# A four-layer transformer kernel on eight cores: other places for work in the group loop, pair sums on GpSimd, a reordered feed-forward part and a changed start

## The chip, the cores and the metric

The kernel runs on all 8 cores of one Trainium2 chip. Each core has TensorE (PE in the profile), VectorE (DVE), ScalarE (ACT), GpSimd (POOL) and SyncE (SP), whose instructions run in order within an engine and are tied to one another by semaphores. The metric is the device time in microseconds of the slowest core. Cores do not exchange data: every core computes the attention of all 8 groups of sequences, and from the expert choice on only its own 4 sequences.

## What is computed

x is 32 sequences of 32 tokens with 128 features. Cut to what matters here:

```python
# layer 0: attention with normalised queries and keys, then experts
h = ln(x) * ln1_g + ln1_b + silu(t) @ W_ada.T + b_ada         # per sequence t
q, k, v = split(h @ Wqkv.T); q, k = ln(q), ln(k)              # 16 heads of 64
x = x + softmax(q @ k.T / 8) @ v @ Wout.T
gate = softmax(tok @ Wgate.T)                                 # 8 experts
vals, idx = top_k(gate.T, 1024 // 8)                          # each expert takes its 128 best of all 1024 tokens
tok[idx] += w * (gelu(ln(tok[idx]) @ fc1 + b1) @ fc2 + b2)
# layers 1 and 2: four times (two each)
x = x + gate_k * (gelu((ln(x) * (1 + scale_k) + shift_k) @ w1 + b1) @ w2 + b2)
# layer 3: graph attention over the first 20 nodes, both directions of adj [32,32,32,11]
cond = adj.sum(-1); vb = adj @ w_bias + b_bias
self = [x, q] @ W_self.T + b_self
out = x + relu(self + sum over d of gat(self, cond_d > 0, vb_d))
```

The expert choice compares gate values over all 1024 tokens, which is why each core runs the attention of all 8 groups up to the gate logits, but keeps full results for its own group, group 0 in its order.

## The kernel before

A group is 4 sequences, 128 tokens, one tile of 128 partitions. The order of the work is written out by hand, for each engine a list of calls, and semaphores hold producers and consumers together. It has these parts.

**The start** (`normalize_first`, `centre`, `modulate`, PE's list before the loop). Token statistics come from VectorE (`token_stats`), their inverse deviation from GpSimd (`token_rstd`), and GpSimd normalises groups 1 to 7 (`normalize`). The four 512-column parts of the query and key weights are freed of their head mean by VectorE (`centre`, `centre_less`, parts 0 and 2) and GpSimd (parts 1 and 3). PE issues fillers, matmuls whose output nobody reads, ahead of its second transpose. An fp32 matmul of the program is two in the trace, so 7 fillers are 14 rows' worth of instructions.

**The group loop**, `for i in range(G)` on PE, ACT and DVE, is a software pipeline: in pass i the queries and keys of group i are made (`queries_keys`, PE L1020), squared (`square`, ACT L459), summed per head (`square_sum`, DVE L687), turned into 1/deviation by a logarithm and an exponential (`head_log` L465, `head_power` L471, ACT) and applied (`scale_heads`, DVE L695). For group i-1 the heads are transposed (`heads_T`, PE L1034), scaled on the way out (`affine`, ACT L479 and L487; `affine_second`, DVE L710) and multiplied (`scores`, PE L1046). For group i-2 follow the softmax (`maximum`, `less_max`, `exponent`, `denominator` DVE L728, `reciprocal` L733, and `divide` on GpSimd L361), the transpose of the weights (`weights_T`, PE L1069), its copy (`copy_aT`, ACT L498) and the folded value and gate products. The core's own work (values, gate probabilities, own attention output, expert input) lies in between, as `own_first` and `own_second`; it uses the two banks that the heads use too, so PE waits there for ACT's and DVE's copies of them.

**The experts**: comparison of the gate values (DVE L775), counts, 8 experts' matmuls, weighted sums.

**The feed-forward stages**, four in a row on 128 tokens: statistics, ACT's logarithm and exponential, normalise (DVE L922), transpose (PE L1365), scale (DVE L926), first matmul (PE L1369), gelu of one or two chunks (ACT L622), second matmul (PE L1378), gate and add (DVE L938 or L940, then L942). Side products of PE are the stage's gate (`stage_gate`, L1186), its bias row (`stage_bias`, L1194), the shift part of the next stage (`later_share`, L1198, and `shared_first`, L1349) and fillers (`stay_busy`, L1013). ACT's gelu and ACT's logarithm need different tables, so two table loads go into each stage.

**The graph layer** ends the program.

## Time and profile before

| what | us |
|---|---|
| median of three runs (151.84 to 156.12) | 153.45 |
| the profiled execution, own time | 152.63 |
| its span on the slowest core (core 3) | 150.6 |
| spans of the eight cores | 148.5 to 150.6 |
| PE busy (share of the span) | 135.4 (90%) |
| DVE busy | 115.5 (77%) |
| ACT busy | 100.7 (67%) |
| POOL busy | 35.1 (23%) |

The profiled execution's own time is 2.0 above its span. The page's chain that ended last is 41% PE, 24% DVE, 12% issue, 11% ACT and 8% POOL, in more than 400 pieces: no engine bounds the whole. A share of busy time is a mean over parts with different limits, and so the trace has to be read part by part. Each row of a timeline is a run of like instructions: start, length, engine, line, names, shapes, how many, and in brackets how long the engine sat idle before it and what it waited for. The granted clock of TensorE is printed as a share of 2.4 GHz.

### The profile page before, as it was taken

The numbers are of one execution on the slowest core, as the hardware profiler recorded it, in microseconds if no ns is written. First come the engines' busy times: TensorE is split into PE (matmuls) and PEld (weight loads), VectorE is DVE, ScalarE is ACT, GpSimd is POOL, SyncE is SP. The second block draws the span as 40 slices with busy tenths as digits, with TensorE's granted clock in tenths as the row PEclk, the third lists the DMA queues.
The fourth block names the chain that finished last, engine by engine and source line by source line (L and its number), as shares of the span: only waits on it lengthen the run. The fifth ranks groups of instructions, "written<-read, shape, count | busy, mean of one in ns | idle before, by whom it ended". The sixth has DMA issues, their size and how long they took to land.

```text
span 150.6 us, 4833 instructions; the slowest of 8 cores (148.5 to 150.6 us)
## 1 busy us (share of the span) xinstructions
PE 135.4 (90%) x1947; PEld 95.9 (64%) x1947; DVE 115.5 (77%) x258; ACT 100.7 (67%) x212; POOL 35.1 (23%) x58
## 2 busy tenths in 40 slices
PE   7999999889996986979999988977999998999982
PEld 5685787645644663547676667856989566558741
DVE  0694758999999999988799978789987443455583
ACT  3103459597994984975967966589986458676270
POOL 1564301999160070076022200500000000000000
PEclk9999999999999999999999999999999999999999
DMA  4899987300703406103400000000000000000000
GB/s 111 226 308 332 353 288 267 157 9 0 279 4 115 168 4 206 73 7 114 171 4 0 7 4 0 4 0 4 0 4 0 2 4 0 0 0 0 4 0 22
DMA packets 3934, 12.24 MB, mean 81 GB/s; under 512 B 700, under 2 KB 1224, under 8 KB 3784
## 3 DMA queue, kind: packets, MB, share of 16 engines
q1 hardware_dynamic: 3912, 11.93, 23.5%
q8 instruction: 16, 0.26, 0.8%
q14 instruction: 6, 0.05, 0.1%
HBM read 11.86 MB, written 0.07 MB: 79 GB/s over the span
## 4 chain that ended last, share of the span: by engine, by line
PE 41%; DVE 24%; issue 12%; ACT 11%; POOL 8%; DMA 2%; SPq 0%; DVEq 0%; ACTq 0%; POOLq 0%
PE PS_ALL L1020 8%; ACT kT L487 4%; DVE cmp L775 4%; DVE ss L687 3%; PE PS_ALL L1260 3%; PE PS_ALL L1034 3%; DVE qkn L695 3%; PE PS_ALL L1013 3%; POOL x L365 3%; PE PS_ALL L1046 2%; DMA x<-in_x 2%; PE PS_ALL L1247 2%; DVE attnT_own L804 2%; PE PS_ALL L1369 2%; PE PS_ALL L1069 2%
## 5 line engine op out<-in xcount | busy, mean ns | idle before, releaser
L1020 PE MATMUL PS_ALL<-wqk,hT 128*128 128x512 f32 x64 | 32.6, 599 | 0.1
L695 DVE TENSOR_TENSOR qkn<-PS_ALL,rstd 128x512 f32<-128x512 f32 x32 | 21.2, 684 | 4.7 <-ACT rstd L471 4.5
L687 DVE TENSOR_REDUCE ss<-sq 128x8 f32<-128x512 f32 x32 | 21.8, 680 | 2.0 <-ACT sq L459 1.7
L459 ACT ACTIVATE sq<-PS_ALL 128x512 f32<-128x512 f32 x32 | 18.9, 598 | 5.5 <-PE PS_ALL L1020 5.1
L1034 PEld LDWEIGHTS PS_ALL<-early,qkn 128*128 128x128 f32 x128 | 14.3, 142 | 12.6 <-issue 8.8
L1034 PE MATMUL PS_ALL<-early,qkn 128*128 128x128 f32 x128 | 17.8, 276 | 3.8 <-ACT aT L498 3.6
L487 ACT ACTIVATE kT<-PS_ALL,early 64x512 f32<-64x512 f32 x24 | 17.7, 772 | 0.1
L361 POOL TENSOR_TENSOR smx<-smx,rden 128x512 f32<-128x512 f32 x6 | 6.3, 1047 | 39.9 <-DVE rden L733 39.9
L465 ACT ACTIVATE vpe<-ss,eps 128x16 f32<-128x16 f32 x16 | 4.9, 307 | 13.6 <-DVE ss L687 13.5
L479 ACT ACTIVATE qT<-PS_ALL,early 128x512 f32<-128x512 f32 x16 | 11.6, 777 | 0.9 <-PE PS_ALL L1034 0.7
L1020 PEld LDWEIGHTS PS_ALL<-wqk,hT 128*128 128x128 f32 x64 | 10.1, 191 | 3.1 <-issue 2.4
L1046 PEld LDWEIGHTS PS_ALL<-kT,qT 128*32 128x32 f32 x512 | 7.5, 110 | 5.0 <-issue 3.8
L1013 PE MATMUL PS_ALL<-fc,early 128*128 128x512 f32 (+1 forms) x24 | 10.0, 508 | 0.0
L509 ACT ACTIVATE hid<-PS_ALL,early 128x128 f32<-128x128 f32 x32 | 8.7, 370 | 1.9 <-PE PS_ALL L1234 1.8
L1234 PE MATMUL PS_ALL<-gT,fc 128*128 128x128 f32 x64 | 8.9, 282 | 0.4 <-issue 0.4
L1247 PE MATMUL PS_ALL<-fc,hid 128*128 128x128 f32 x64 | 8.6, 279 | 0.5 <-ACT hid L509 0.5
L1046 PE MATMUL PS_ALL<-kT,qT 128*32 128x64 f32 x512 | 8.8, 221 | 0.2 <-ACT kT L487 0.2
L775 DVE TENSOR_TENSOR cmp<-wout_nat,padj 128x1024 bf16<-128x1024 f32 x7 | 8.3, 1218 | 0.0
L1247 PEld LDWEIGHTS PS_ALL<-fc,hid 128*128 128x128 f32 x64 | 7.7, 192 | 0.9 <-issue 0.7
L1234 PEld LDWEIGHTS PS_ALL<-gT,fc 128*128 128x128 f32 x64 | 7.8, 191 | 0.7 <-issue 0.6
L710 DVE TENSOR_SCALAR kT<-PS_ALL,early 64x512 f32<-64x512 f32 x8 | 6.6, 819 | 1.4 <-PE PS_ALL L1034 1.2
L728 DVE TENSOR_REDUCE den<-smx 128x16 f32<-128x512 f32 x8 | 5.5, 683 | 1.3 <-ACT smx L493 1.2
(213 smaller groups left out, 257.5 us busy)
## 6 DMA issues: line engine op xcount, KB each, us to landing
fc<-in_fc SPq DMA_DIRECT2D x8, 512.0 KB, 4.3
mid_sb<-in_mid SPq DMA_DIRECT2D x1, 1666.0 KB, 16.4
wqk<-in_wqk SPq DMA_DIRECT2D x4, 256.0 KB, 5.9
rows_sb<-in_rows SPq DMA_DIRECT2D x1, 774.0 KB, 18.9
mid_sb<-in_ada SPq DMA_DIRECT2D x1, 512.0 KB, 7.4
wout_nat<-in_wout_nat SPq DMA_DIRECT2D x1, 512.0 KB, 9.3
wv_nat<-in_wv_nat SPq DMA_DIRECT2D x1, 512.0 KB, 10.4
wv<-in_wv SPq DMA_DIRECT2D x1, 512.0 KB, 11.4
```

Source lines behind the costliest of these rows:

```text
L459: AC(sq[:, c % 2, :], qk_bank(c), ACT.Square).then_inc(sq_done, 1)
L479: AC(qT[:, rs, :], heads_bank(g, r).rearrange("p (r t) -> p r t", r=4), ACT.Identity, scale=col("qn_g"), bias=col("qn_b")).then_inc(t_copi ...
L487: last = AC(kT[hs, rs, :, par, :], heads_bank(g, r)[hs, :].rearrange("p (r b t) -> p r b t", r=4, t=N), ACT.Identity, scale=col("kn_g")[hs ...
L687: V.tensor_reduce(ss[:, 8 * c:8 * (c + 1)], sq[:, c % 2, :].rearrange("p (h d) -> p h d", d=HD), AX.X, ALU.add).then_inc(ss_done, 1)
L695: V.tensor_tensor(heads(qkn[:, cs]), heads(qk_bank(c)), over(rstd[:, 8 * c:8 * (c + 1)], 8, HD), ALU.mult).then_inc(qkn_done, 1)
L775: V.tensor_tensor(cmp[:, g, :, :], own_p[:, :, :], over(padj[:, g, :], E, P) if g else ordered[:, :, :], ALU.is_lt).then_inc(cmp_done, 1)
L1013: M(out[:, 0:width], ident, fc1[:, 0, 0:width], start=True, stop=True, skip_group_check=True)
L1020: M(qk_bank(c), hT[:, P * g:P * (g + 1)], wqk[:, CH * c:CH * (c + 1)], start=True, stop=True).then_inc(qk_mm, 1)
L1034: last = TR(heads_bank(g, r)[:, P * j:P * (j + 1)], qkn[:, CH * r + P * j:CH * r + P * (j + 1)], ident)
L1046: last = M(S0[bs, :].rearrange("p (u r m) -> p u r m", u=2, m=N)[:, :, r, :], qT[:, r, bs], kT[:, r, b, :, :], start=True, stop=True)
L1234: last = M(hid_bank(e)[:, P * c:P * (c + 1)], fc1[:, e, P * c:P * (c + 1)], gT[:, :], start=True, stop=True)
L1247: last = M(out_of(e), hid[:, e % NHID, c, :], fc2[:, e, c, :], start=(c == 0), stop=(c == DC - 1))
```

## The change

It has these parts; the line numbers of the changed kernel run 13 to 27 higher.

- Start: the tokens of groups 0 to 2 come in two transfers (group 0 alone, then groups 1 and 2 behind the first quarter of the weights). VectorE takes the statistics of group 0 alone, modulates group 0 before it centres weight part 0, and takes the statistics of groups 1 and 2 after that. GpSimd clears `kT` at the beginning and `attnT_own` ahead of the last statistics, and normalises groups 1 and 2 together. PE issues 3 fillers where it issued 7. The statistics of groups 3 to 7 come earlier in pass 1.
- Loop: for groups 1 to 5 GpSimd adds the two halves of each head's 32 exponentials, and the two halves of that sum (`halve`), and VectorE sums 8 values where it summed 32; `denominator` and `reciprocal` stand after `affine_second` and `square_sum(g, 1)`. PE's `own_first` follows `queries_keys(g, 3)`. ACT's `copy_aT` stands ahead of `head_log(g, 1)` and `square(g, 3)` ahead of `own_first`. The four blocks of `own_blocks` go 2, 1, 1 into passes 3, 4, 5 (before: 2, 2). The last two steps of `gate_probs(0)` are gone, since nobody reads their result.
- Adjacency sums (`cond`, `amask`, `vb`) move out of pass 5 into feed-forward stages 0 and 1.
- Feed-forward: PE's gate, bias and share products of a stage stand before the stage's transpose and no longer between the first and the second matmul; the fillers before the transpose fall from 2 x 512 columns to none in stage 0 and from 512 to 256 columns in the others; two pairs of graph offsets go between the first and the second matmul of stages 2 and 3.
- Graph layer: PE multiplies by `vT` ahead of `qWnz`; one of ACT's four value copies goes to DVE, and DVE's copy of `wT` goes ahead of its sums.

```diff
             sp.dma_start(early[:, :], T["early"]).then_inc(d_early, 16)
-            sp.dma_start(x[:, 0:AHEAD, :], T["x0"]).then_inc(d_x0, 16)
+            sp.dma_start(x[:, 0, :], T["x0"]).then_inc(d_x0, 16)
             for c in range(4):
+                if c == 1:
+                    sp.dma_start(x[:, 1:AHEAD, :], T["x1"]).then_inc(d_x1, 16)
                 sp.dma_start(wqk[:, CH * c:CH * (c + 1)], T["wqk"][c]).then_inc(d_wqk[c], 16)
...
+            def halve(g):
+
+                pool.wait_ge(exp_done, g + 1)
+                halves, whole = half_sums, by_head(smx[:, :])
+                PT(halves, whole[:, :, 0:16], whole[:, :, 16:32], ALU.add).then_inc(half_done, 1)
+                pool.wait_ge(half_done, 2 * g - 1)
+                PT(halves[:, :, 0:8], halves[:, :, 0:8], halves[:, :, 8:16], ALU.add).then_inc(half_done, 1)
+
             def divide(g):
...
+                if g in POOLED:
+                    halve(g)
                 pool.wait_ge(rden_done, g + 1)
...
             token_rstd(0)
-            normalize(1)
+            nc.gpsimd.memset(kT[:, :, :, :, :], 0.0).then_inc(own_zero, 1)
             token_rstd(1)
-            normalize(2)
+            for g in range(1, AHEAD):
+                normalize(g)
             for c in (1, 3):
...
                 PT(w, w, wmean[:, 8 * c:8 * (c + 1)].unsqueeze(2).to_broadcast([P, 8, HD]), ALU.subtract).then_inc(wc_done[c % 2], 1)
-            nc.gpsimd.memset(kT[:, :, :, :, :], 0.0).then_inc(own_zero, 1)
+            nc.gpsimd.memset(attnT_own[:, :, :], 0.0).then_inc(own_zero, 1)
             token_rstd(2)
...
                 normalize(g)
-            nc.gpsimd.memset(attnT_own[:, :, :], 0.0).then_inc(own_zero, 1)
             nc.gpsimd.memset(gw[:, :, :, :], 0.0).then_inc(gzero, 1)
...
                 square(g, 2)
+                square(g, 3)
                 own_first(i)
-                square(g, 3)
-                head_log(g, 1)
                 if g2 >= 0:
                     copy_aT(g2)
+                head_log(g, 1)
                 if i in (3, 6):
...
             def denominator(g):
-                dve.wait_ge(exp_done, g + 1)
-                V.tensor_reduce(den[:, :], by_head(smx[:, :]), AX.X, ALU.add).then_inc(den_done, 1)
+                if g in POOLED:
+                    dve.wait_ge(half_done, 2 * g)
+                else:
+                    dve.wait_ge(exp_done, g + 1)
+                V.tensor_reduce(den[:, :], half_sums[:, :, 0:8] if g in POOLED else by_head(smx[:, :]), AX.X, ALU.add).then_inc(den_done, 1)
...
             normalize_first()
-            token_stats(range(*STATS[1]))
-            centre(0)
-            centre_less(0)
             dve.wait_ge(shift_mm, 1)
...
             modulate(0)
+            centre(0)
+            centre_less(0)
+            dve.wait_ge(d_x1, 16)
+            token_stats(range(*STATS[1]))
             centre(1)
...
                     modulate(i + 1)
+                if i == 1:
+                    dve.wait_ge(d_x, 16)
+                    token_stats(range(*STATS[2]))
                 if i == 7:
...
                 if i == 4:
-                    gate_probs(0)
-                if i == 5:
-                    dve.wait_ge(adj_done, 2)
-                    V.tensor_reduce(cond[:, :], adjf[:, :].rearrange("p (k l) -> p k l", l=L), AX.X, ALU.add).then_inc(cond_done, 1)
-                    V.tensor_reduce(vb[:, :], adjw[:, :].rearrange("p (k l) -> p k l", l=L), AX.X, ALU.add).then_inc(vb_done, 1)
-                    dve.wait_ge(cond_done, 1)
-                    V.tensor_scalar(amask[:, :], cond[:, :], 0.0, None, ALU.is_gt).then_inc(amask_done, 1)
+                    gate_probs(0, range(3))
+                if g1 >= 0:
+                    affine_second(g1)
+                square_sum(g, 1)
                 if g2 >= 0:
...
                     reciprocal(g2)
-                if g1 >= 0:
-                    affine_second(g1)
-                square_sum(g, 1)
-                if i == 1:
-                    dve.wait_ge(d_x, 16)
-                    token_stats(range(*STATS[2]))
-                if i in (3, 4):
-                    own_blocks((2 * i - 6, 2 * i - 5))
+                if i in (3, 4, 5):
+                    own_blocks({3: (0, 1), 4: (2,), 5: (3,)}[i])
                 if g2 >= 0:
...
                     V.tensor_copy(qW[:, :], QW).then_inc(qW_done, 1)
+                if k == 0:
+                    dve.wait_ge(adj_done, 2)
+                    V.tensor_reduce(cond[:, :], adjf[:, :].rearrange("p (k l) -> p k l", l=L), AX.X, ALU.add).then_inc(cond_done, 1)
+                    dve.wait_ge(cond_done, 1)
+                    V.tensor_scalar(amask[:, :], cond[:, :], 0.0, None, ALU.is_gt).then_inc(amask_done, 1)
+                if k == 1:
+                    V.tensor_reduce(vb[:, :], adjw[:, :].rearrange("p (k l) -> p k l", l=L), AX.X, ALU.add).then_inc(vb_done, 1)
                 dve.wait_ge(f_2, k + 1)
...
             transpose_h(0)
-            for _ in range(7):
+            for _ in range(3):
                 M(S1[:, 0:2 * P].rearrange("p (r t) -> p r t", t=P), ident, ident.unsqueeze(1).to_broadcast([P, 2, P]), start=True, stop=True)
...
                     folded_values(g2)
+                queries_keys(g, 3)
                 own_first(i)
-                queries_keys(g, 3)
                 if i == 0:
...
                     M(stage_bank(k, c)[:, 0:P], mid(f"f1w{k}", c), fh[:, :], start=False, stop=True).then_inc(f_1, 1)
-                stage_gate(k)
-                stage_bias(k)
-                if k < 3:
-                    later_share(k + 1)
-                else:
-                    M(QW, cond_tok[:, :, :].rearrange("p b t -> p (b t)"), mid("wsq"), start=True, stop=True).then_inc(qw_mm, 1)
+                if k == 2:
+                    graph_offsets(0)
+                if k == 3:
+                    graph_offsets(1)
                 for c in range(CHUNKS[k]):
...
                 last.then_inc(f_2, 1)
-                if k > 0:
-                    graph_offsets((0, 1, 3)[k - 1])
-                if k + 1 < 4:
-                    shared_first(k + 1)
-                    stay_busy(bank(k % 2), 1)
-                else:
+                if k == 3:
                     pe.wait_ge(gadd_done, 4)
                     graph_offsets(2)
+                    graph_offsets(3)
+                    break
+                shared_first(k + 1)
+                stage_gate(k + 1)
+                if k < 2:
+                    later_share(k + 2)
+                else:
+                    M(QW, cond_tok[:, :, :].rearrange("p b t -> p (b t)"), mid("wsq"), start=True, stop=True).then_inc(qw_mm, 1)
+                stage_bias(k + 1)
+                stay_busy(bank(k % 2), 1, 2 * P)
...
             stay_busy(bank(1), 1, 2 * P)
+            pe.wait_ge(vT_done, 1)
+            M(X[:, 0:P], mid("wsv"), vT[:, :], start=True, stop=False)
             pe.wait_ge(qWnz_done, 1)
-            M(X[:, 0:P], qWnz[:, :], ident, start=True, stop=False)
-            pe.wait_ge(vT_done, 1)
-            M(X[:, 0:P], mid("wsv"), vT[:, :], start=False, stop=True).then_inc(self_mm, 1)
+            M(X[:, 0:P], qWnz[:, :], ident, start=False, stop=True).then_inc(self_mm, 1)
             M(bank(2)[:, P:2 * P], vT[:, :], mid("wsv"), start=True, stop=True).then_inc(own_f, 1)
```

Three places of the order. The first is GpSimd's list at the start, from the first statistics to the last normalisation (`vpe` and `rstd` are the inverse deviation, `x<-x,mv,rstd` a group normalised). Before:

```order
L353 TENSOR_SCALAR vpe<-mv 128x2
L355 TENSOR_TENSOR rstd<-vpe,neghalf 128x2
L365 TENSOR_SCALAR x<-x,mv,rstd 128x128
L353 TENSOR_SCALAR vpe<-mv 128x1
L355 TENSOR_TENSOR rstd<-vpe,neghalf 128x1
L365 TENSOR_SCALAR x<-x,mv,rstd 128x128
L374 TENSOR_TENSOR wqk<-wqk,wmean 128x512 x2
L375 MEMSET kT 128x2048
L353 TENSOR_SCALAR vpe<-mv 128x5
L355 TENSOR_TENSOR rstd<-vpe,neghalf 128x5
L365 TENSOR_SCALAR x<-x,mv,rstd 128x128 x5
L379 MEMSET attnT_own 128x2048
```

Now:

```order
L357 TENSOR_SCALAR vpe<-mv 128x1
L359 TENSOR_TENSOR rstd<-vpe,neghalf 128x1
L382 MEMSET kT 128x2048
L357 TENSOR_SCALAR vpe<-mv 128x2
L359 TENSOR_TENSOR rstd<-vpe,neghalf 128x2
L379 TENSOR_SCALAR x<-x,mv,rstd 128x128 x2
L389 TENSOR_TENSOR wqk<-wqk,wmean 128x512 x2
L390 MEMSET attnT_own 128x2048
L357 TENSOR_SCALAR vpe<-mv 128x5
L359 TENSOR_TENSOR rstd<-vpe,neghalf 128x5
L379 TENSOR_SCALAR x<-x,mv,rstd 128x128 x5
L394 MEMSET gw 128x1024
```

The first normalisation, which PE's second transpose waits for, stood behind the first `rstd`; now it stands behind the statistics of groups 1 and 2, while the two clearings have moved ahead.

The second is ACT's list from the end of pass 3 into pass 4 (`sq` are squares, `aT` the transposed attention weights of group 1, `vpe` and `rstd` the deviation of group 3's keys). Before:

```order
L471 ACTIVATE rstd<-vpe 128x16
L459 ACTIVATE sq<-PS_ALL 128x512
L517 COPY v_own<-PS_ALL 128x512
L459 ACTIVATE sq<-PS_ALL 128x512
L465 ACTIVATE vpe<-ss,eps 128x16
L498 COPY aT<-PS_ALL 128x512
L503 ACTIVATE gsub<-gsub 128x8
L471 ACTIVATE rstd<-vpe 128x16
L459 ACTIVATE sq<-PS_ALL 128x512
L479 ACTIVATE qT<-PS_ALL,early 128x512 x2
L493 ACTIVATE smx<-smx 128x512
```

Now:

```order
L485 ACTIVATE rstd<-vpe 128x16
L473 ACTIVATE sq<-PS_ALL 128x512 x2
L531 COPY v_own<-PS_ALL 128x512
L512 COPY aT<-PS_ALL 128x512
L479 ACTIVATE vpe<-ss,eps 128x16
L517 ACTIVATE gsub<-gsub 128x8
L485 ACTIVATE rstd<-vpe 128x16
L473 ACTIVATE sq<-PS_ALL 128x512
L493 ACTIVATE qT<-PS_ALL,early 128x512 x2
L507 ACTIVATE smx<-smx 128x512
```

The copy of `aT` was behind `vpe`, which needs DVE's last square sum; it is ahead of it now, and both squares are ahead of the copy of `v_own`.

The third is PE's list in feed-forward stage 1 (`fxn` is transposed, `gT` and `fhid` are multiplied). Before:

```order
L1349 MATMUL PS_ALL<-tokens_of,share 128x128 x2
L1013 MATMUL PS_ALL<-fc,early 128x512
L1365 MATMUL PS_ALL<-early,fxn 128x128
L1013 MATMUL PS_ALL<-fc,early 128x256
L1369 MATMUL PS_ALL<-gT,mid_sb 128x128 x2
L1186 MATMUL PS_ALL<-mid_sb,silu_tok 128x128
L1194 MATMUL PS_ALL<-rows_sb,early 128x128
L1198 MATMUL PS_ALL<-mid_sb,shift 4x128
L1378 MATMUL PS_ALL<-mid_sb,fhid 128x128 x2
```

Now:

```order
L1371 MATMUL PS_ALL<-tokens_of,share 128x128 x2
L1208 MATMUL PS_ALL<-mid_sb,silu_tok 128x128
L1220 MATMUL PS_ALL<-mid_sb,shift 4x128
L1216 MATMUL PS_ALL<-rows_sb,early 128x128
L1034 MATMUL PS_ALL<-fc,early 128x256
L1389 MATMUL PS_ALL<-early,fxn 128x128
L1034 MATMUL PS_ALL<-fc,early 128x256
L1393 MATMUL PS_ALL<-gT,mid_sb 128x128 x2
L1400 MATMUL PS_ALL<-mid_sb,fhid 128x128 x2
```

Three products that stood between the first and the second matmul of the stage stand ahead of its transpose, where a filler of 512 columns is now one of 256.

## Rows read from the trace of the kernel before

**Rows 1.** Which cores are slowest: core, span, mean granted clock
```profile
core 0: 148.8 us, clock 0.998
core 3: 150.6 us, clock 0.999
```

**Rows 2.** Core 3 in stretches: length, busy (count) of PE, PEld, DVE, ACT, POOL; clock, DMA
```profile
46.70:57.63 10.93, 9.03 (x175) 5.90 (x174) 10.54 (x23) 8.13 (x17) 2.80 (x7) 1.00 0.27 99
57.63:70.50 12.87, 10.59 (x199) 6.73 (x198) 12.24 (x23) 9.22 (x20) 5.04 (x4) 1.00 0.27 90
```

**Rows 3.** Timeline (start, length, what; [idle before]), PE of core 3, start
```profile
6.85 4.89 PE L1260 MATMUL PS_ALL<-early 128*128 128x256 f32 x14
11.69 1.02 PE L1020 MATMUL PS_ALL<-wqk,hT 128*128 128x512 f32 x2
```

**Rows 4.** Timeline of PE, core 0, the start
```profile
6.85 3.19 PE L1260 MATMUL PS_ALL<-early 128*128 128x256 f32 x14
```

**Rows 5.** Timeline of core 3, the start: statistics, GpSimd
```profile
4.26 0.48 DVE L655 BATCH_NORM_STATS2 st<-x 128x6 f32<-128x128 f32 x2 [4.26 <-DMA x<-in_x]
6.26 0.86 POOL L365 TENSOR_SCALAR x<-x,mv,rstd 128x128 f32<-128x128 f32 x1
```

**Rows 6.** Timeline of core 3, end of pass 3 and pass 4
```profile
48.11 0.31 ACT L465 ACTIVATE vpe<-ss,eps 128x16 f32<-128x16 f32 x1 [2.16 <-DVE ss L687]
48.32 0.57 ACT L498 COPY aT<-PS_ALL 128x512 f32<-128x512 f32 x1
49.03 1.06 PE L1034 MATMUL PS_ALL<-early,qkn 128*128 128x128 f32 x8 [1.31 <-ACT aT L498]
```

**Rows 7.** Groups by shape, DVE: busy, mean ns, idle before
```profile
L728 DVE TENSOR_REDUCE den<-smx 128x16 f32<-128x512 f32 x8 | 5.5, 683 | 1.3 <-ACT smx L493 1.2
L804 DVE STREAM_TRANSPOSE attnT_own<-attn_own 32x512 f32<-32x512 f32 x4 | 2.8, 700 | 0.1
L833 DVE TENSOR_REDUCE cond<-adjf 128x40 f32<-128x440 f32 x1 | 0.6, 600 | 0.0
```

**Rows 8.** Timeline, a DVE sum over 128 columns
```profile
138.07 0.29 DVE L946 TENSOR_REDUCE nzs<-x 128x1 f32<-128x128 f32 x1
```

**Rows 9.** Groups of instructions by shape, GpSimd
```profile
L361 POOL TENSOR_TENSOR smx<-smx,rden 128x512 f32<-128x512 f32 x6 | 6.3, 1047 | 39.9 <-DVE rden L733 39.9
L406 POOL TENSOR_TENSOR rows_sb<-rows_sb 128x128 f32<-128x128 f32 x1 | 0.5, 455 | 0.1
```

**Rows 10.** Timeline of core 3, pass 5
```profile
65.62 1.09 PE L1212 MATMUL PS_ALL<-attnT_own,v_own 128*64 128x128 f32 x16 [0.89 <-ACT kT L487]
```

**Rows 11.** Timeline of core 3, feed-forward stages 0, 1 and 3
```profile
118.93 0.34 DVE L922 TENSOR_SCALAR fxn<-x,fmv,frstd 128x128 f32<-128x128 f32 x1 [0.60 <-ACT frstd L617]
119.78 0.27 PE L1365 MATMUL PS_ALL<-early,fxn 128*128 128x128 f32 x1
120.97 0.63 ACT L622 ACTIVATE fhid<-PS_ALL,early 128x128 f32<-128x128 f32 x2 [0.77 <-PE PS_ALL L1369]
122.80 0.35 DVE L938 SCALAR_TENSOR_TENSOR ft<-PS_ALL,maskf,gates 128x128 f32<-128x128 f32 x1 [0.23 <-PE PS_ALL L1378]
126.32 0.63 ACT L622 ACTIVATE fhid<-PS_ALL,early 128x128 f32<-128x128 f32 x2 [0.43 <-PE PS_ALL L1369]
127.89 0.29 DVE L940 TENSOR_TENSOR ft<-PS_ALL,gates 128x128 f32<-128x128 f32 x1 [0.36 <-PE PS_ALL L1378]
136.77 0.61 PE L1378 MATMUL PS_ALL<-mid_sb,fhid 128*128 128x128 f32 x4
137.41 0.29 DVE L940 TENSOR_TENSOR ft<-PS_ALL,gates 128x128 f32<-128x128 f32 x1 [0.15 <-PE PS_ALL L1378]
```

**Rows 12.** Timeline of core 3, GpSimd and DVE at the same time
```profile
95.26 1.05 POOL L361 TENSOR_TENSOR smx<-smx,rden 128x512 f32<-128x512 f32 x1 [9.08 <-DVE rden L733]
95.83 0.51 DVE L759 TENSOR_TENSOR prob<-gsub,grden 128x24 f32<-128x24 f32 x1
104.01 0.18 DVE L759 TENSOR_TENSOR prob<-gsub,grden 128x24 f32<-128x24 f32 x1
```

## What the change will do to the time

> **What bounds the kernel now.** I read the spans by core first, then the busy time in stretches, then the timeline of the stretches where PE is idle, the groups by shape for durations, and the chain of waits to see who is late.
>
> The slowest core is core 3, and it is 1.8 us behind core 0 at the same granted clock [rows 1]. The start shows why. The same 14 fillers take 4.89 us on core 3 and 3.19 on core 0 [rows 3, 4]: 3.19 is 0.22 each and a tail, and the 1.70 more is eight of them at twice that. So TensorE ran at the 1.2 GHz level on core 3 into the fillers and at 2.4 on core 0, though the clock column prints full level for both. The slowest core is thus one that came to full rate late, and a term at the start counts if it holds for such a core.
>
> In the loop the passes with little own work are full of PE work. Two are not: from 46.70 PE is busy 9.03 of 10.93 us, and from 57.63, 10.59 of 12.87, while DVE has 10.54 and 12.24 [rows 2]. The timeline says what they wait for. ACT sat idle 2.16 until DVE's last square sum, took the logarithm, and only then copied aT, for which PE had waited 1.31 [rows 6]. In pass 5 PE waited 0.89 for ACT's kT before the own attention product, with the fourth query and key product queued behind it [rows 10]. In both passes DVE runs almost without a break, so its own list is the next limit.
>
> In the feed-forward stages nothing is full; each is one chain through DVE, ACT and PE. There, the first result after ACT's second gelu chunk comes late: chunk end 121.60, then ft at 122.80; in stage 1 126.95 and 127.89 [rows 11].
>
> **Start, +0.1 us.** Group 0's transfer is a third of the old one, so its statistics begin before the 4.26 of now [rows 5]; I take 3.85, between the end of the transfer ahead of it and 4.26. The first transpose is held by the fillers in front of it and gains some 0.6 us. It buys nothing: PE's second transpose stands ahead of the first query and key product, and needs GpSimd's first normalisation. That ended at 7.12 [rows 5]. Now DVE does modulation (0.35), centring (0.65 and 0.69) and then two statistics (0.7, as now) and is done at about 8.95; GpSimd adds 1.2 for the deviation and 0.86 for one group [rows 5], so 11.1. The first product starts at 11.3, not 11.69 on core 3. GpSimd then has a second group (0.8) and weight part 1 (1.05 for this shape [rows 9]), ready at 13.0, and PE's second product was at 12.98. Gain and loss cancel on core 3: +0.1. On core 0, which had it at 11.27, it is a loss of 1.7 us and core 0 becomes as slow as core 3. The added transfer costs SyncE some 0.4 us of issue for each later transfer; none was late. Half a microsecond to and fro stays open, if DVE and GpSimd hold each other up.
>
> **Start, clock, +1.5 us.** With 3 fillers PE ends them at about 7.5 (full rate) or 8.8 (half), and is idle until 11.1. On core 3 PE was busy all this time and was at half rate through eight of fourteen fillers [rows 3]. With less work it can only get there later. What half rate costs: a product pair of 512 columns takes 0.86 at full and 1.71 at half rate. Four pairs and the filler pair between them are 3.9 us at full rate, and 3.9 more at half; with the small products some 4.5. But 1.6 us of the first pass is waiting for weight part 1 and comes off. So 0 to 4; I take 1.5, as two of the four pairs at half rate, since the two that follow part 1 run back to back. The slowest of eight cores counts, which speaks against 0.
>
> The Trainium skill (TensorE: Matmul & The Clock Gate, Part 1, "What's actually happening") says that the throttled state is the default and activity releases it. By that rule a cut in fillers is a cost in any case, and the sum would keep this term; a reading of the granted clock column alone would have it at 0. By that rule, the fillers of core 3 agree: 4.89 against 3.19 us.
>
> **Loop, -2.2 us.** I walk the square sum that ends a pass, since ACT's next logarithm waits for it.
> - Pass 3: DVE is the limit. It loses 0.39 (den: 0.68 over 512 columns [rows 7], 0.29 over 128 [rows 8]). -0.4.
> - Pass 4: den 0.39, one transpose of 0.70 [rows 7] and two dropped gate steps of 0.2 less on DVE are 1.5. aT is copied before the logarithm: PE's 1.31 goes, and 0.57 of ACT work leaves the path to rstd [rows 6]. Behind it ACT's kT copies and DVE are late next. -1.3 more.
> - Pass 5: the adjacency sums (0.60 twice, 0.2) and 0.39 leave DVE, 0.70 comes in: -1.1 on DVE. PE's fourth product fills the 0.89 [rows 10]. But ACT's kT copies then hold the next rstd. -0.3 more.
> - Passes 6, 7 and the end: PE's stall for aT at the end of the loop goes. -0.2.
>
> Bounds: all idle PE time in the two passes, 1.90 + 2.28 = 4.2 [rows 2], and 0.4, pass 3 alone.
>
> What carries the halving is GpSimd. A 256-column addition lies between 0.45 (128) and 1.05 (512) [rows 9]; I take 0.65, and 0.45 for the second, with gaps 1.2 after the exponential. DVE's in-order den is reached 1.2 to 2.2 after it, because affine and a square sum now stand between. So it is hidden, by 0 to 1 us. At 1.05 each, 0.9 of DVE waiting shows in two or three passes, with the scaling of the next heads queued behind; ACT's kT copies cover half. Weights are needed by PE a microsecond after the division ends, so the later division costs nothing.
>
> The earlier statistics and clearings free GpSimd in pass 2 by some 2 us, and PE's waits there go, but ACT and DVE hold that pass; I cost it at 0.
>
> **Feed-forward, -2.2 us.** Stage 0: fxn is ready at 119.27 and its transpose runs at 119.78, behind the fillers [rows 11]. Gate, share and bias, 1.0 us, end before fxn: -0.4. Then each second matmul: four L1378 to ft take 0.64 (136.77 to 137.41 [rows 11]); two of them can go before the second chunk, so ft comes 0.48 after the chunk's end, with 0.05 for the signal. It comes after 1.20, 0.94 and, in stage 3, 0.65: -0.72, -0.46, -0.17, and stage 2, with one chunk, is like stage 1: -0.46. With the 0.4 that makes -2.2. The cover: the three products, up to 1.0 and a filler of 0.43, lie in the 2.2 us in which DVE and ACT make fxn, and the graph offsets (0.44) beside the gelu. The cond sum (0.60 [rows 7]) and amask follow gate and share on DVE and end 0.2 before the second matmul; if they were late, stage 0 pays at most 0.6. GpSimd's offset follows in stages 1 and 2, before its first use.
>
> **Graph layer, 0.** The self product gains 0.2; at the end DVE copies wT before two sums of 0.48, and loses 0.1 to 0.2.
>
> **Sum.** The profiled execution took 152.63 with a span of 150.6. 152.63 + 0.1 + 1.5 - 2.2 - 2.2 = 149.8. Its time is 0.8 under the median of the three runs; the median of the changed kernel may be higher by as much.
>
> **Rivals.**
> - *No price for the clock*: every core is at full rate when the first product starts, as six of eight were after the old fillers. 152.63 + 0.1 - 4.4 = 148.3.
> - *The loop keeps its length*: each stall that is taken from aT and the own products returns as a wait for kT or rstd. For it: ACT and DVE are within 1 us of PE in pass 4. Against it: DVE itself loses 1.5 and 1.1. Only 0.2 of 2.2 comes: 151.8.
> - *GpSimd and DVE in each other's way*. prob with 24 columns took 0.51 and ended with the addition on GpSimd at 96.3, where its fellow took 0.18 [rows 12]. Now GpSimd adds during prob of group 0 and normalises while DVE centres. 0.5 + 0.9: 151.2. The Trainium skill (SBUF — State Buffer, "Who interferes with whom") has a DVE instruction with two SBUF inputs wait for a GpSimd one that reads SBUF. By that rule the trace agrees, 0.51 against 0.18, and only these places are touched, since scaling reads PSUM.
> - *Slower*: half rate lasts beyond the first pass. Then the small products and the next pass's 11 us of PE work pay too. It decides where half rate lasts past about 19 us (4.4 us given back); lasting to 23 it costs 7.7: 155.9. Against it: no stretch after 10.3 us ran at half rate in the trace, and PE is busy from 13 on.
>
> **Chances.** Forecast 0.44, no price for the clock 0.28, loop keeps its length 0.14, GpSimd and DVE 0.08, slower 0.06. The first takes 148.9 to 150.9. The range goes from the second case's 148.3 less 0.9 for a longer loop gain, 147.4, to 152.6, over the third and fourth. Two per cent is about what a measurement tells from no change: under 150.4 it is faster. All of the second case, half of the first and some of the noise in the rest make 0.53; slower than 156.5 needs the last case or two together, 0.05; the rest is 0.42.
>
> **What would show it.** PE L1020's first start near 11.3 on all cores, its pairs 1.71 apart on the slowest; L1034 in pass 4 without a wait for aT; passes 4 and 5 together near 22 us; DVE den of 0.29 without idle time before it; ft 0.5 after the second chunk and stages of 4.3 to 4.6 us. The forecast fails if the first product starts under 10, if den waits for GpSimd, if passes 4 and 5 still take 23.8, or if cores differ as much as now.

## The result, and the profile after

The changed kernel takes 148.84 us (median of four runs, 147.96 to 149.2), and the kernel before, on the same chip, 153.14. The ratio is 0.9725, with a 95% interval of 0.969 to 0.976: faster by 2.75%. The forecast was 149.8, in a range of 147.4 to 152.6. In some executions of these kernels the cores of one die are slower, at a lower clock, and the ratios leave those executions out.

The profiled execution took 148.89, with a span of 147.0 on core 0. Three rows of the spans by core [rows 1]:

```profile
core 0: 147.0 us, clock 0.965
core 1: 144.8 us, clock 0.995
...
core 3: 145.3 us, clock 1.000
```

The cores differ by as much as before (2.2 us for 2.1), but now the clock column shows why. From the page, three of the groups, by line, engine, operation and shapes, with busy us and mean ns, then the idle time ahead of them:

```profile
L1055 PE MATMUL PS_ALL<-early,qkn 128*128 128x128 f32 x128 | 18.3, 277 | 1.5 <-ACT wout_nat L545 0.6
...
L479 ACT ACTIVATE vpe<-ss,eps 128x16 f32<-128x16 f32 x16 | 4.9, 308 | 5.9 <-DVE ss L701 5.6
...
L365 POOL TENSOR_TENSOR sc<-smx 128x256 f32<-128x256 f32 x5 | 3.7, 731 | 18.2 <-ACT smx L507 18.2
```

The first two of them before the change:

```profile
L1034 PE MATMUL PS_ALL<-early,qkn 128*128 128x128 f32 x128 | 17.8, 276 | 3.8 <-ACT aT L498 3.6
...
L465 ACT ACTIVATE vpe<-ss,eps 128x16 f32<-128x16 f32 x16 | 4.9, 307 | 13.6 <-DVE ss L687 13.5
```

PE's head transposes (L1055) waited 3.8 in the whole program, 3.6 of it for aT, and wait 1.5 now, for other things; ACT's logarithm (L479) waits 5.9 for DVE's square sums where it waited 13.6. GpSimd's first addition takes 731 ns; 650 had been taken. DVE's five halved sums wait 0.1 in all, here on core 3:

```profile
L745 DVE TENSOR_REDUCE den<-sc 128x16 f32<-128x128 f32 x5 | 1.4, 278 | 0.1
```

Where the time went is read best from one event that every pass has, the start of its last square sum on DVE, L701 (L687 before). In passes 3 and 4 on core 3 it starts at 47.59 and 57.04, so pass 4 is 9.45 long. Read so, from the timelines of core 3, the program before and after is, in us (the stages go from one bn_stats of a feed-forward stage to the next, the last to the sum nzs):

| | before | after | difference |
|---|---|---|---|
| start, to the end of pass 0 | 17.78 | 18.95 (core 0: 20.50) | +1.17 (+2.72) |
| pass 1 | 10.15 | 10.15 (core 0: 10.40) | 0 (+0.25) |
| pass 2 | 8.99 | 8.79 | -0.20 |
| passes 3, 4, 5 | 10.49, 10.99, 10.29 | 9.69, 9.45, 8.99 | -0.80, -1.54, -1.30 |
| passes 6, 7 | 11.10, 9.30 | 11.45, 8.69 | +0.35, -0.61 |
| end of loop and experts | 28.74 | 28.41 | -0.33 |
| stages 0 to 3 | 5.70, 5.02, 4.79, 4.74 | 4.67, 4.67, 4.41, 4.67 | -1.03, -0.35, -0.38, -0.07 |
| graph layer | 12.49 | 12.26 | -0.23 |

From pass 2 on all eight cores have these lengths within 0.04. Only the start differs. Behind the start the change gives 6.5 us; the slowest core loses 2.97 of it at the start and in pass 1. Passes 4 and 5 between these events, as stretches of core 3 in the form of [rows 2], before and then after:

```profile
47.41:58.40 10.99, 9.09 (x174) 5.91 (x173) 10.60 (x24) 8.13 (x17) 2.80 (x7) 1.00 0.31 105
58.40:68.69 10.29, 8.01 (x175) 5.10 (x174) 9.70 (x20) 8.39 (x17) 3.63 (x4) 1.00 0.24 95
```

```profile
47.59:57.04 9.45, 8.89 (x173) 5.94 (x173) 9.16 (x20) 8.16 (x18) 3.83 (x9) 1.00 0.35 117
57.04:66.03 8.99, 8.30 (x176) 5.18 (x174) 8.76 (x17) 7.90 (x16) 3.93 (x7) 1.00 0.30 111
```

DVE was the fullest engine of both and still is. PE was idle for 1.90 and 2.28 in them and is idle for 0.56 and 0.69.

**The start after.** The chain of waits on core 3 names it, in order of time (start, us, what):

```profile
5.33 1.80 DVE xn L676
...
8.67 0.69 DVE wqk L695
...
9.36 0.40 DVE st L669 x2
...
11.16 1.83 POOL x L379 x2
```

The normalisation of group 0 took 1.80 us, and 0.35 in the kernel before. The timelines of DVE and GpSimd on core 0 show what ran beside it:

```profile
5.44 1.79 DVE L676 TENSOR_SCALAR xn<-x,mv,rstd 128x128 f32<-128x128 f32 x1 [0.38 <-POOL rstd L359]
5.70 1.53 DVE L805 TENSOR_SCALAR shiftb<-PS_ALL,early 128x32 f32<-128x32 f32 x1
```

```profile
5.35 1.80 POOL L382 MEMSET kT<- 128x2048 f32 x1
```

GpSimd began its clearing of kT 0.09 earlier, and both end within 0.08 of each other. PE waited 1.71 for xn, and then 2.13 more for GpSimd's normalisation of group 1 (core 0):

```profile
7.29 0.33 PE L1029 MATMUL PS_ALL<-early,xn 128*128 128x128 f32 x1 [1.71 <-DVE xn L676]
7.46 2.39 PE L1282 MATMUL PS_ALL<-early 128*128 128x256 f32 x6
11.98 0.47 PE L1029 MATMUL PS_ALL<-early,x 128*128 128x128 f32 x1 [2.13 <-POOL x L379]
12.25 1.91 PE L1041 MATMUL PS_ALL<-wqk,hT 128*128 128x512 f32 x2
...
14.81 4.37 PE L1041 MATMUL PS_ALL<-wqk,hT 128*128 128x512 f32 x6
```

The same on core 3:

```profile
7.44 2.77 PE L1282 MATMUL PS_ALL<-early 128*128 128x256 f32 x6
12.01 0.34 PE L1029 MATMUL PS_ALL<-early,x 128*128 128x128 f32 x1 [1.80 <-POOL x L379]
...
14.05 2.84 PE L1041 MATMUL PS_ALL<-wqk,hT 128*128 128x512 f32 x6 [0.41 <-POOL wqk L389]
```

Six products take 4.37 on core 0 and 2.84 on core 3. From core 0's busy time in stretches (the number behind the brackets of POOL is the granted clock):

```profile
7.00:8.00 1.00, 0.71 (x4) 0.61 (x5) 0.58 (x4) 0.00 (x0) 0.16 (x1) 0.92 0.85 266
...
16.00:17.00 1.00, 1.00 (x2) 0.34 (x2) 0.00 (x0) 0.24 (x1) 1.00 (x2) 0.50 0.99 315
```

Five of eight cores (0, 2, 5, 6, 7) ran some products of pass 0 at the 1.2 GHz level; they had run fillers at 2.4 GHz (core 0 two of its six, the others all) and had stood idle ahead of them or behind them. Cores 1, 3 and 4 ran all six fillers at half rate, and none of their products.

### The profile page after: what moved, and what is told of

Read it like the earlier page. It is cut to its first block, busy times and chain, and to the rows that moved or that the text cites. A ratio compares the mean times of both kernels' runs of the same rounds, so it can differ in the third digit from the quotient of the medians.

```text
span 147.0 us, 4820 instructions; the slowest of 8 cores (144.8 to 147.0 us)
## 1 busy us (share of the span) xinstructions
PE 132.9 (90%) x1935; PEld 94.2 (64%) x1935; DVE 113.5 (77%) x257; ACT 100.6 (68%) x211; POOL 41.2 (28%) x68
## 4 chain that ended last, share of the span: by engine, by line
PE 47%; DVE 26%; issue 11%; ACT 10%; DMA 2%; POOL 2%; SPq 0%; DVEq 0%; ACTq 0%; POOLq 0%
PE PS_ALL L1041 12%; PE PS_ALL L1055 5%; DVE cmp L792 4%; DVE qkn L709 4%; ACT kT L501 4%; DVE ss L701 4%; PE PS_ALL L1067 3%; PE PS_ALL L1034 2%; PE PS_ALL L1269 2%; DMA x<-in_x 2%; PE PS_ALL L1400 2%; PE PS_ALL L1090 2%; ACT sq L473 2%; PE PS_ALL L1234 1%; PE PS_ALL L1393 1%
## 5 line engine op out<-in xcount | busy, mean ns | idle before, releaser
L1041 PE MATMUL PS_ALL<-wqk,hT 128*128 128x512 f32 x64 | 35.5, 646 | 0.0
L701 DVE TENSOR_REDUCE ss<-sq 128x8 f32<-128x512 f32 x32 | 21.7, 679 | 4.1 <-ACT sq L473 3.9
L473 ACT ACTIVATE sq<-PS_ALL 128x512 f32<-128x512 f32 x32 | 18.3, 594 | 6.0 <-PE PS_ALL L1041 5.7
L1055 PEld LDWEIGHTS PS_ALL<-early,qkn 128*128 128x128 f32 x128 | 14.3, 142 | 10.5 <-DVE qkn L709 5.7
L1055 PE MATMUL PS_ALL<-early,qkn 128*128 128x128 f32 x128 | 18.3, 277 | 1.5 <-ACT wout_nat L545 0.6
L1041 PEld LDWEIGHTS PS_ALL<-wqk,hT 128*128 128x128 f32 x64 | 11.1, 208 | 2.9 <-issue 2.5
L512 ACT COPY aT<-PS_ALL 128x512 f32<-128x512 f32 x8 | 4.7, 592 | 6.4 <-PE PS_ALL L1090 6.3
L479 ACT ACTIVATE vpe<-ss,eps 128x16 f32<-128x16 f32 x16 | 4.9, 308 | 5.9 <-DVE ss L701 5.6
L365 POOL TENSOR_TENSOR sc<-smx 128x256 f32<-128x256 f32 x5 | 3.7, 731 | 18.2 <-ACT smx L507 18.2
```

Source lines behind the costliest of these rows:

```text
L473: AC(sq[:, c % 2, :], qk_bank(c), ACT.Square).then_inc(sq_done, 1)
L701: V.tensor_reduce(ss[:, 8 * c:8 * (c + 1)], sq[:, c % 2, :].rearrange("p (h d) -> p h d", d=HD), AX.X, ALU.add).then_inc(ss_done, 1)
L1041: M(qk_bank(c), hT[:, P * g:P * (g + 1)], wqk[:, CH * c:CH * (c + 1)], start=True, stop=True).then_inc(qk_mm, 1)
L1055: last = TR(heads_bank(g, r)[:, P * j:P * (j + 1)], qkn[:, CH * r + P * j:CH * r + P * (j + 1)], ident)
```

## The experiments

All runs but one (four fillers on the kernel before) are on the changed kernel, with one part of it changed or two parts together. The changed kernel itself was timed in one set, and the runs in three later ones, on three chips, each beside the kernel before, whose medians there were 153.07, 152.85 and 152.31 (153.14 in the first). So a difference of times between sets is good to some tenths only, and the ratio to the kernel before (0.9725 for the changed kernel) compares better. Pass lengths are from one profiled execution of each run, where they agree across cores as above; the first pass differs between cores and executions, and a time also holds the accident of which core loses most in it, so the later passes are the finer measure.

### The clearing of kT behind the weight parts

```diff
             token_rstd(0)
-            nc.gpsimd.memset(kT[:, :, :, :, :], 0.0).then_inc(own_zero, 1)
...
+            nc.gpsimd.memset(kT[:, :, :, :, :], 0.0).then_inc(own_zero, 1)
             nc.gpsimd.memset(attnT_own[:, :, :], 0.0).then_inc(own_zero, 1)
             token_rstd(2)
```

> The changed kernel, with GpSimd's clearing of kT put back behind the two weight parts, where it stood before. In the trace of the changed kernel DVE's normalisation of group 0 (L676) took 1.80 us, where it took 0.35 before the change, and ended with that clearing (1.80 us on GpSimd). Theory: the two hold each other up, and the clearing costs the start 1.45 us less the 0.1 to 0.2 for which something else was late. Then L676 takes 0.35 here, the first transpose runs near 6.0 (7.3), and GpSimd's first two normalisations and the first query and key product come 1.3 earlier, at 10.4 to 10.9 (11.7 to 12.25): 148.8 - 1.3 = 147.5. Rival: the clearing, now in GpSimd's way ahead of the third deviation, holds up the normalisations of groups 3 to 7 or DVE in pass 1, and the gain goes there: 148.5 to 149. The clock: with 3 fillers PE is idle for as long as before (2.4 to 3.4 us), so the cores that fell to half rate fall again.

147.77 us, ratio 0.9653 (0.963 to 0.968). Of core 0, DVE and then GpSimd:

```profile
5.34 0.35 DVE L676 TENSOR_SCALAR xn<-x,mv,rstd 128x128 f32<-128x128 f32 x1 [0.38 <-POOL rstd L359]
5.61 0.30 DVE L805 TENSOR_SCALAR shiftb<-PS_ALL,early 128x32 f32<-128x32 f32 x1
```

```profile
9.72 1.58 POOL L379 TENSOR_SCALAR x<-x,mv,rstd 128x128 f32<-128x128 f32 x2
```

1.44 us come off L676 and 1.41 off the start of GpSimd's normalisations (11.13 before). The slowest first pass ends at 19.29 and not 20.50, and those of the two cores without a half-rate product at 17.31 and 17.90, where the changed kernel's three stood at 18.55 to 19.02. So the clearing cost 1.1 to 1.2 us. In its new place (from 13.56) the clearing overlaps a square sum of DVE (from 15.18, still 0.69), which it does not slow. The clock still falls: six cores ran some of their eight product matmuls at half rate, cores 3 and 5 the first five.

### Seven fillers, alone and with that

```diff
-            for _ in range(3):
+            for _ in range(7):
```

> The changed kernel with 7 fillers instead of 3. In its trace cores 0, 2, 5, 6 and 7 show a granted clock of 0.5 in part of the first pass, and core 0, the slowest, is 2.2 us behind core 1, which shows none. Theory: the idle time of 2.4 to 3.4 us after the fillers brings the clock down; with 14 matmuls instead of 6 PE is idle for 0.5 to 1.8 us, no core falls, and the slowest core ends the first pass near 19.0 (20.50 now): 148.8 - 1.5 = 147.3. Rival 1: the clock falls whatever stands there: 148.8. Rival 2: on a core that runs its fillers at half rate they take 6 us, end at 13.4 and put off the first product by 1.4: 149.5 to 150.2.

148.04 us, ratio 0.970 (0.965 to 0.975). No product runs at half rate on any core, and the slowest first pass ends at 19.19. On four cores 6 or 8 of the fillers ran at half rate, as here on core 3:

```profile
7.55 4.87 PE L1282 MATMUL PS_ALL<-early 128*128 128x256 f32 x14
12.26 0.27 PE L1029 MATMUL PS_ALL<-early,x 128*128 128x128 f32 x1
```

They end when the other operand arrives, and cost at most 0.3. So the fall of the clock in the first pass of the changed kernel was due to the missing fillers. In the first passes it is worth 1.3 us, in the medians 0.8, and the intervals of the two ratios overlap, so the time alone does not show it. The rest goes at the end of the program: from nzs on this run takes 12.7 to 13.2 and the changed kernel 12.2 to 12.3, all of it behind the issue of the output's transfer (see the old start below).

> Both edits: the clearing of kT behind the weight parts, and 7 fillers. If both theories hold the gains add: 148.8 - 1.3 - 1.5 = 146.0, and the first product starts at 10.4 to 10.9 on all cores with the clock at full rate. If the clock doesn't hang on the fillers, 147.5. If half-rate fillers are late for the second transpose (from 6.0, 14 of them end at 12), 147 to 148.

147.17 us, ratio 0.964 (0.958 to 0.970): 1.2 more than expected of both, 0.3 to 0.8 of it at the end of the program again. In the profile seven cores end their first pass between 17.46 and 18.09. Before the change the two late cores stood at 17.67 and 17.78, but the other six at 15.76 to 16.57. Core 5 ends it at 20.34. Its DVE waited for weight part 0:

```profile
8.49 0.69 DVE L690 TENSOR_REDUCE wmean<-wqk 128x8 f32<-128x512 f32 x1 [1.77 <-DMA wqk<-in_wqk]
...
9.82 0.48 DVE L669 BATCH_NORM_STATS2 st<-x 128x6 f32<-128x128 f32 x2
```

In the new order the statistics of groups 1 and 2 stand behind that transfer; in the old one they stood ahead of it. PE was idle for 3.20 between fillers and second transpose, and in spite of the 7 fillers the first two product matmuls then ran at half rate. This core is 2.2 us later for both. It is no single case: in three of the ten profiled executions with the new start one core waits 1.7 us or more there, longest in the run with the own work's old places, on core 1, whose first pass ended at 23.35:

```profile
11.35 0.69 DVE L690 TENSOR_REDUCE wmean<-wqk 128x8 f32<-128x512 f32 x1 [3.61 <-DMA wqk<-in_wqk]
```

In the four profiled executions with the old start no core waited longer than 0.66. Whether the new order of transfers brings the late ones about, or only makes them dearer, is open.

### The old start on the changed kernel, with 7 and with 4 fillers

The transfers, the statistics in pairs, GpSimd's and DVE's lists up to the first pass, all as before the change.

> The changed kernel with the whole start of the kernel before: three groups of x in one transfer, statistics of two groups first, GpSimd's order and DVE's order of before up to the first pass, 7 fillers. The loop, the feed-forward stages and the graph layer stay changed. Theory: the parts are independent, and the new start costs 2.7 us on the slowest core (the first pass's last square sum at 17.78 before the change and 20.50 after): 148.8 - 2.7 = 146.1. Rival: the loop takes back what the start loses, since later passes wait for the normalisations of groups 3 to 7 on GpSimd: 147.5 to 148.5. For the prediction's own terms: it had put the start at +1.6 and the rest at -4.4, which would give 148.2 minus 0.8 here.

147.05 us, ratio 0.961 (0.958 to 0.964). First passes end at 15.66 to 16.28, and at 18.16 on core 5, where fillers were late:

```profile
7.25 4.87 PE L1279 MATMUL PS_ALL<-early 128*128 128x256 f32 x14
```

By the profiles the new start costs 2.6 us (20.50 against 18.16, and 0.25 in pass 1), by the medians 1.8; passes 1 to 7 are the same with either (save for 0.1 in pass 6 on one core). What is missing lies again behind the output's issue. The DMA view of the last 5 us of core 3, this run:

```profile
q8 instruction: 1, 0.02, 1.0%
...
out<-x SPq DMA_DIRECT2D x1, 64.0 KB, 2.3
```

A block of instructions is fetched there, and the output needs 2.3 us to land. Now with 4 fillers.

```diff
-            for _ in range(7):
+            for _ in range(4):
```

> The start of the kernel before, on the changed loop and feed-forward stages, with 4 fillers (8 matmuls) instead of 7 (14). In the run with 7 the second transpose stood behind the last filler on all cores, with GpSimd's first normalisation done 2.8 us earlier; and the one core (5) that ran its first 8 fillers at half rate ended its first pass at 18.16, the others at 15.7 to 16.3. Theory: what the fillers need to do is done after 8 at half rate; with 4 the core that comes late starts its first product 1.3 us earlier, near 10.7, at full rate, and a core at full rate starts it when DVE's modulation of group 0 ends, near 9.0. Slowest first pass 16.8: 147.05 - 1.3 = 145.7. Rival 1: with 4 fillers the clock falls in the first products, as with 3 fillers in the changed start: 147 to 148.5. Rival 2: the first pass then waits for weight part 1 (ready at 11.0), and gains 0.3 at most on cores at full rate, but all of it on the late ones: 146 to 146.7.

144.78 us, ratio 0.945 (0.942 to 0.948), with all spans between 142.1 and 143.0. This is the fastest kernel of the study, 4.1 us under the changed one by the medians and 4.2 by the ratios. Core 1, one of three where the fillers ran at half rate:

```profile
6.89 3.62 PE L1279 MATMUL PS_ALL<-early 128*128 128x256 f32 x8
10.30 0.40 PE L1026 MATMUL PS_ALL<-early,x 128*128 128x128 f32 x1
...
11.88 2.84 PE L1038 MATMUL PS_ALL<-wqk,hT 128*128 128x512 f32 x6
```

The products are at full rate on all cores. The slowest first pass moved from 18.16 to 16.79, by 1.4 where 1.3 was expected. The other 0.7 or so is the output, in the same view of core 3, where no instruction is fetched now:

```profile
out<-x SPq DMA_DIRECT2D x1, 64.0 KB, 1.6
```

All three runs of the changed kernel with 7 fillers have 16 fetched blocks on that queue in the page and a late output; those with 3 or 4 have 15. The kernel before has 16 as well, but its output lands in 1.6, so there the last fetch doesn't meet it. In the three runs the last fetch starts at most 0.2 ahead of the output's issue (0.5 behind it on one core), and 0.9 to 1.0 ahead of it in the kernel before. That the fetch delays the output is read from the coincidence; no run moved it by itself.

### Four fillers on the kernel before

> The kernel before the change with 4 fillers instead of 7, nothing else. With 4 fillers on the old start the changed kernel was 2.3 us faster than with 7 (144.78 against 147.05). Theory: this is a matter of the start alone, so it is worth as much here: the second transpose stands behind 8 matmuls and not 14, a core with 8 fillers at half rate starts its first product at 10.5 and not 11.7, and 153.1 becomes 151.0 to 151.8. Rival: the clock of some cores falls here in the first pass, whose length differs not at all (10.15), and the time stays at 153 or rises.

153.06 us, ratio 1.004 (0.999 to 1.010): nothing. All first passes end by 16.29, yet core 0 has a span of 150.4 where the others have 149.0, since its pass 2 took 10.36 and not 8.99. Its timeline of PE, then its clock in stretches:

```profile
26.71 0.33 PE L1008 MATMUL PS_ALL<-early,x 128*128 128x128 f32 x1 [0.55 <-POOL x L365]
26.87 1.84 PE L1020 MATMUL PS_ALL<-wqk,hT 128*128 128x512 f32 x2
```

```profile
26.00:28.00 2.00, 1.45 (x15) 0.67 (x4) 1.97 (x4) 0.68 (x3) 2.00 (x3) 0.74 0.73 305
28.00:30.00 2.00, 2.00 (x8) 1.48 (x7) 2.00 (x5) 0.99 (x2) 2.00 (x4) 0.50 0.25 90
```

PE waited 0.55 for GpSimd's normalisation of group 3, and the clock was down behind it. All cores have that wait here and in the kernel before (0.54 to 0.56). The changed kernel has none, nor has it with the old start:

```profile
26.58 0.33 PE L1026 MATMUL PS_ALL<-early,x 128*128 128x128 f32 x1
```

There the clearing of kT stands in its old place, so it is not what makes the difference; what remains at this place is that the statistics of groups 3 to 7 come earlier (GpSimd begins group 3 at 22.45 on core 0, and here at 25.86). The stall in pass 2 is the likely reason that 4 fillers gain on the one kernel and not on the other, but no run moved the statistics alone. The four fillers are not all of it either: in executions of the kernel before, with 7, some cores have a granted clock of 0.985 to 0.987 and spans of about 150 too, and no trace shows where it fell.

### The loop and the feed-forward part, undone piece by piece

Pass lengths and the way from the last pass to the first stage, core 3, in us:

| run | pass 3 | 4 | 5 | 6 | 7 | to stage 0 | sum against changed |
|---|---|---|---|---|---|---|---|
| changed kernel | 9.69 | 9.45 | 8.99 | 11.45 | 8.69 | 28.41 | |
| no halving | 10.09 | 9.85 | 9.39 | 11.45 | 8.69 | 28.41 | +1.20 |
| logarithm ahead of aT | 9.82 | 10.03 | 9.45 | 11.32 | 9.29 | 28.76 | +1.99 |
| own product and its copy first | 9.69 | 9.45 | 9.80 | 11.34 | 9.05 | 28.42 | +1.07 |
| own work's old places | 9.69 | 10.19 | 9.42 | 10.87 | 8.69 | 28.41 | +0.59 |

On core 3 the four sums make 4.85, more than the 4.43 that the loop and its end gained, so the parts overlap.

```diff
-POOLED = range(1, G - 2)
+POOLED = range(0)
```

> The changed kernel with no denominator halved on GpSimd: DVE adds 512 columns again in all passes (0.68 instead of 0.28). Affine copies and a square sum still stand ahead of it. Read pass by pass (from the last square sum of one pass to that of the next; in the changed kernel 10.15, 8.80, 9.69, 9.45, 8.99, 11.45, 8.69 us for passes 1 to 7). Theory, as predicted: DVE is the limit of passes 3 to 5 and each gets 0.4 longer, the others nothing: 148.8 + 1.2 = 150.0. Rival 1: only pass 3, where DVE was full: 149.2. Rival 2: every halved pass: 150.8. Rival 3: GpSimd's additions hold DVE up, and without them nothing is lost: 148.8.

149.44 us, ratio 0.977 (0.973 to 0.980). The passes say exactly what the theory said: 0.40 in each of passes 3, 4 and 5, nothing elsewhere. The time is 0.6 longer and not 1.2; the slowest first pass ended at 19.82 in this profile, against 20.50.

```diff
+                head_log(g, 1)
                 if g2 >= 0:
                     copy_aT(g2)
-                head_log(g, 1)
```

> The changed kernel with ACT's order of before at the end of a pass: the logarithm of the second half, and only then the copy of aT. In the profile before, PE waited 1.31 us for aT in pass 4 (48.11 to 49.03). Theory: pass 4 and the one behind it get 0.9 to 1.3 longer, and the end of the loop 0.1 to 0.3: 148.8 + 1.2 = 150.0. Rival 1: PE has the fourth product behind the own work now, so it still has work while aT is late, and the wait comes at logits and folded values in a smaller size: 148.9 to 149.2. Rival 2: the copy ahead of the logarithm costs 0.57 on the way to rstd in the passes where nothing waits for aT, and undoing it gains there: 148.3.

150.12 us, ratio 0.980 (0.977 to 0.983). The theory's 0.9 to 1.3 for passes 4 and 5 came as 0.58, on four of the cores and nothing on the others, and 0.46; but pass 3, pass 7 and the end of the loop lose 0.13, 0.60 and 0.35 besides, and pass 6 gains 0.13. The sum is 1.99 on those four cores and 1.41 on the others, the largest of the four.

> The changed kernel with the first own product of a pass ahead of the fourth query and key product on PE, and its copy ahead of the fourth square on ACT, as before. Theory, as predicted: in pass 5 PE waits for ACT's last kT copy before the own attention product with the fourth product queued behind it; that pass gets 0.6 to 0.9 longer, and passes 3 and 4, where DVE sets the length, nothing: 148.8 + 0.8 = 149.6. Rival 1: ACT's copy (0.57) ahead of the fourth square delays the last square sum in passes 2, 3, 4, 5 and 7 by 0.3 to 0.6 each: 150.5 to 151.5. Rival 2: DVE covers both: 148.8.

Ratio 0.983 (0.977 to 0.989). Pass 5 loses 0.81, as expected, and pass 7 loses 0.36, which was not.

> The changed kernel with DVE's own work where it stood before: the adjacency sums (cond, vb: 0.60 each, amask 0.2) in pass 5 and not in the feed-forward stages, two transposes of the own attention in pass 4 and none in pass 5. Passes 1 to 7 are 10.15, 8.80, 9.69, 9.45, 8.99, 11.45, 8.69 in the changed kernel, stages 4.67, 4.67, 4.41, 4.66. Theory: DVE sets both passes, as undoing the halving showed (0.40 more in each of passes 3, 4 and 5, to a hundredth). Then pass 4 gets the 0.70 of a transpose, pass 5 1.4 - 0.7 = 0.7, the stages stay: 148.8 + 1.4 = 150.2. Rival 1: another engine stands close behind DVE and each pass gets less: 149.3. Rival 2: the sums also cost the stages something where they are, and that comes back: 149.6.

Ratio 0.979 (0.972 to 0.985). Of the 1.4 expected less than half came. Pass 4 loses 0.74, one transpose, and pass 5 loses 0.43; but pass 6 is 0.58 shorter with the old places. Most of what the new places take out of passes 4 and 5 comes back in pass 6, and 0.59 remains. The stages did not change: the sums are hidden there.

In the feed-forward part, PE's list of before:

```diff
-            shared_first(0)
-            stage_gate(0)
-            later_share(1)
-            stage_bias(0)
+            shared_first(0)
+            stay_busy(bank(2), 2)
...
                     M(stage_bank(k, c)[:, 0:P], mid(f"f1w{k}", c), fh[:, :], start=False, stop=True).then_inc(f_1, 1)
+                stage_gate(k)
+                stage_bias(k)
```

> The changed kernel with PE's order of before in the feed-forward stages (gate, bias and share behind the first matmuls of a stage, ahead of the second ones; graph offsets 0, 1, 3, 2; fillers of 512 columns); the adjacency sums stay between DVE's gate and residual. Stages are 4.67, 4.66 and 4.41 us in the changed kernel, 5.70, 5.02 and 4.78 before. Theory, as predicted: the four products ahead of the second matmuls cost 0.72, 0.46, 0.46, 0.17, and the start of stage 0 0.4: 148.8 + 2.1 = 150.9, with ft 1.2 behind stage 0's second gelu chunk. Rival: part of it is due to the shorter fillers or to DVE, and the stages come out at 5.2, 4.8 and 4.6: 149.8.

152.82 us, ratio 1.001 (0.998 to 1.005): 4.0 us slower than the changed kernel (4.4 by the ratios), double the expectation. The stages are 6.11, 5.10, 6.94 and 4.74 on core 3. The waits of PE in that stretch, and the stretches of stage 2 on core 3 and then on core 2:

```profile
PE PS_ALL L1378 <- POOL aoff L445: 1.1, 1, 1.1
```

```profile
126.00:133.00 7.00, 6.07 (x25) 3.97 (x25) 2.46 (x9) 3.61 (x6) 0.71 (x2) 0.76 0.01 2
```

```profile
126.00:133.00 7.00, 6.78 (x32) 4.12 (x33) 2.96 (x11) 4.51 (x8) 0.07 (x1) 1.00 0.01 2
```

The old order asks for the graph offsets a stage earlier, ahead of the next stage's first product, and the adjacency sums were not ready for it: PE waited 1.1 for them (aoff) behind stage 1. In stage 0 the sum of cond stood ahead of ft besides (6.11 for 5.70). On six cores the clock then fell, and stage 2 took 6.9 to 7.0; on two it did not, and took 5.58.

> The run before this one (own work and adjacency sums as they stood before the change), and PE's order of before in the feed-forward stages too. Undoing that order alone made the stages 6.11, 5.10, 5.58 to 7.04, 4.74, more than the 5.70, 5.02, 4.79, 4.74 of before. Theory: the excess came from the adjacency sums, which in that run stood in the stages without the PE order that goes with them: PE waited 1.1 us for aoff behind stage 1, and on six cores the granted clock fell in stage 2. With the sums in the loop the stages are those of before, 20.25 in all against 18.41: +1.8 on the run with the own work as before. Rival: PE's order costs the excess by itself, and the stages stay at 22 to 24: +3.5 to +5.

Ratio 0.995 (0.987 to 1.003). The stages are 5.69, 5.02, 4.79 and 4.74 again, 1.83 more than in the changed kernel, so the order with its fillers is worth 1.8, and the excess came from the sums in their new place. What the shorter fillers give and what the order gives was not separated. The two moves belong together: with the sums still in the loop the new order works, with the old order the sums must not move.

## Why the prediction came out as it did

149.8 was forecast and 148.84 measured. The total is near, and two of its terms are off by more than the total is: the start costs 1.4 more than predicted, and the work behind it gives 2.1 more. That they offset each other is luck. One of the prediction's own signs of failure came true, "if cores differ as much as now": 2.2 us, and 2.1 before. And the first product starts at 11.70 to 12.25, not near 11.3.

- **Start, +0.1: failed.** It is +1.2 on a core without half-rate products. The step that failed is "Now DVE does modulation (0.35), centring ... and is done at about 8.95". It was at 9.94, because the clearing of kT, moved to GpSimd's third place, was costed at nothing. I had listed "GpSimd and DVE in each other's way" as a rival, with two places, and neither was this one. With the clearing moved back and 7 fillers, seven cores stand at 17.46 to 18.09, the slowest before at 17.78, and core 0 at 17.94 where it had 16.07: the rest of the term, +0.1 on the slowest and the loss of 1.7 on core 0, holds within 0.3. The eighth core does not: "none was late" said the prediction of the transfers, and the one that it waited for was. The Trainium skill (SBUF — State Buffer, "Who interferes with whom") says that a VectorE instruction in a two-port mode and a GpSimd one exclude each other, and that the later one waits for the whole of the earlier; a `tensor_scalar` from SBUF to SBUF can be in such a mode. By that rule the trace agrees: 1.79 beside the clearing and 0.35 without, while a sum, which has no such mode, kept its 0.69. I had used that section for instructions with two inputs alone; the instruction of [rows 12] on GpSimd, which I called an addition, is the division.
- **Clock, +1.5: right in size, wrong in its cores.** Core 0 ended its first pass 1.55 behind core 3, and lost 0.25 more in pass 1: 1.8; with 7 fillers the slowest core has 1.6 of it back (1.31 and 0.25). But I expected the late cores to pay ("With less work it can only get there later"). They paid nothing, so that the size came out is in part luck. Those that paid had been at full rate in the fillers and fell back. Seven fillers remove it although four cores ran most of them at half rate, so the cause is what PE does not do in the gap, and not how late a core comes to full rate.
- **Loop, -2.2: mis-sized, it is -4.4** (-4.10 in the passes, -0.33 behind them). The halving is the three times 0.40 that were taken. The aT exchange was costed in pass 4 and, at 0.2, at the end; it gave 0.13, 0.58, 0.46, 0.60 and 0.35, and took 0.13 in pass 6. In pass 5 "ACT's kT copies then hold the next rstd. -0.3 more" was the failed step: the pass gained 1.30, and undoing the own product's place alone gives 0.81 of it back. Pass 3 gained 0.80, of which the halving and the aT exchange explain 0.53; the other 0.27 was not tried. Pass 2, costed at 0, gained 0.20. Passes 4 and 5 together take 18.44 and took 21.28. The 23.8 and 22 of the prediction are not of these lengths: the second stretch of [rows 2] is 12.87 long, and pass 5 is 10.29; the fall was to be 1.8 and is 2.84. The whole gain also lies above the prediction's own bound of 4.2, since it counted the idle time of PE in two passes alone, and the rest of the loop and its end gained 1.59.
- **The halving's cover** held: DVE's den waits 0.1 in all, though the first addition took 0.73.
- **Feed-forward, -2.2: -1.83.** Stage 0 gave 1.03 (1.12 predicted), stages 1 and 2 gave 0.35 and 0.38 (0.46 each), stage 3 0.07 (0.17). The mechanism is visible in stage 0 on core 3:

```profile
115.69 0.35 DVE L934 TENSOR_SCALAR fxn<-x,fmv,frstd 128x128 f32<-128x128 f32 x1 [0.60 <-ACT frstd L631]
...
116.09 0.33 PE L1389 MATMUL PS_ALL<-early,fxn 128*128 128x128 f32 x1
...
117.33 0.63 ACT L636 ACTIVATE fhid<-PS_ALL,early 128x128 f32<-128x128 f32 x2 [0.38 <-PE PS_ALL L1393]
...
118.54 0.35 DVE L957 SCALAR_TENSOR_TENSOR ft<-PS_ALL,maskf,gates 128x128 f32<-128x128 f32 x1 [0.53 <-PE PS_ALL L1400]
```

The transpose follows fxn by 0.05 where it stood 0.51 behind it, after fillers, and ft comes 0.58 after the second chunk's end (117.96), against 1.20 [rows 11]. The small shortfall in each later stage was not tried.
- **Graph layer, 0:** -0.23. That would be the self product's 0.2 without the expected loss; no run undid it.
- Of the rivals, none was the case by itself. The loop did not keep its length, and half rate did not last (the sum for that rival, to 23 us, is 156.0 and not 155.9): core 0 was at full rate again by 18, save for 0.25 in pass 1.

## What to carry to other kernels

When an instruction is moved on one engine, look at what then runs beside it on the other engine of the pair, writes too: a clearing off every critical path cost 1.1 us by standing beside a 0.35 us normalisation. Ask of fillers two things separately, how many a late core needs and whether one that is early stands idle behind them; here 3 left a gap, 7 were too many on the old start, and 4 were 2.3 us better than 7, some 0.7 of it at the output. Ask of each wait for a transfer what stands behind it in the list, since all of that is late when the transfer is. And find the gain of a software pipeline by the same event in every pass, since lengths that repeat to 0.01 us settle what a timed run with differing starts can't.

## What the runs showed that I had not expected

- A 0.35 us `tensor_scalar` on DVE became 1.80 beside a GpSimd clearing that only writes, and the next one queued behind it became 1.53.
- The clock fell behind short waits of PE: 0.55 us in pass 2 of the kernel before with 4 fillers (product pair 1.84 for 1.03), on one core of eight, while the others had the same wait and stayed at full rate.
- With six or eight more filler matmuls on PE one more block of instructions is fetched, and where that fetch fell beside the output's transfer, the output landed after 1.9 to 2.5 us and not 1.5 to 1.6.
- The clock column showed 1.00 on core 3 through fillers that took 2.77 for six and 0.50 or 0.92 on core 0 through those that took 2.39, so the column of the first microseconds is to be held against the lengths of instructions.
